# Masks by engine and head group in one attention, positions of the values product in another

## The diff under test

In the first attention the choice between TensorE and GpSimd now depends on the group too. Before, both halves of head j = 0 had their mask added by TensorE in every group (8 units of 32). Now that holds only in groups 0, 3, 7 and 11, in which GpSimd also makes masks; in the other twelve the second half of j = 0 (4 units of 32) goes to GpSimd. In the second attention the five pieces stand behind units 1, 4, 7, 10 and 13 of a phase instead of 3, 5, 7, 9 and 11; ScalarE takes the inverse rows at unit 14 instead of 13, VectorE scales the result at unit 15 instead of 14.

```diff
@@ biased_attention
-        SUMMED = HG - 1
...
-        by_pool = lambda u: place(u)[1] >= HG - SUMMED
-
-        sums_before = lambda it, u: it * 8 * SUMMED + sum(by_pool(x) for x in range(u))
+        def by_pool(it, u):
+
+            makes_masks = it == 0 or it % G == G - 1 and it < NBG - 1
+            _, j, half = place(u)
+            return j > 0 or half == 1 and not makes_masks
+
+        def sums_before(it, u):
+
+            return sum(by_pool(g, x) for g in range(it) for x in range(U)) + sum(by_pool(it, x) for x in range(u))
...
-                    if not by_pool(u):
+                    if not by_pool(it, u):
                         if g == 0 and j == 0:
                             pe.wait_ge(mask_made, r * KT + tile + 1)
                         for i in range(2):
...
@@ causal_attention
-        PIECES = (3, 5, 7, 9, 11)
+        PIECES = (1, 4, 7, 10, 13)
...
-                        if u % NU == 14:
+                        if u % NU == 15:
                             phase_before(it, u, first, take)
...
-                        if u % NU == 13:
+                        if u % NU == 14:
                             phase_before(it, u, first, take_inverse)
```

More of the change, by code:

```diff
@@ L386, in scores @@
                         mm = pe.matmul(psum[:, bank + i, :], q_pair[:, pair % 2, j, P * half:P * (half + 1)],
-                                       k_stack[:, g % 2, j, 512 * i:512 * (i + 1)], start=by_pool(u), stop=True)
+                                       k_stack[:, g % 2, j, 512 * i:512 * (i + 1)], start=by_pool(it, u), stop=True)
                     mm.then_inc(scored, 1)
@@ L447, in add_bias @@
                     need(dve, exped, number - 1)
-                    if by_pool(u):
+                    if by_pool(it, u):
                         dve.wait_ge(summed, sums_before(it, u) + 1)
```

## The program it belongs to

```python
# layer 2
scores = jnp.einsum('bhqd,bhkd->bhqk', q / math.sqrt(HEAD_DIM), k)
scores = scores + attention_bias                       # (4, 16, 1024, 1024)
scores = jnp.where(src_mask, -jnp.inf, scores.astype(jnp.float32))
probs = jax.nn.softmax(scores, axis=-1).astype(v.dtype)
ctx = jnp.einsum('bhqk,bhkd->bhqd', probs, v)
...
# layer 3
scores = jnp.einsum('bhqd,bhkd->bhqk', Q, K) / np.sqrt(D_HEAD)
scores = jnp.where(causal, scores, -jnp.inf)
attn = jax.nn.softmax(scores, axis=-1)
ctx = jnp.einsum('bhqk,bhkd->bhqd', attn, V)
```

## Where the time went without the edit

| | before |
|---|---|
| median of 3 runs (lowest, highest) | 4182.16 us (4180.64, 4186.59) |
| profiled execution, its own time / span | 4180.86 us / 4179.1 us |
| TensorE busy | 3962.9 us, 95% |
| VectorE / ScalarE / GpSimd busy | 62% / 50% / 32% |
| GpSimd's mask addition (L561) | x384, mean 2154 ns, 813.1 us |
| ScalarE's exponential, first attention (L508) | x512, mean 1152 ns |
| VectorE's bias addition, first attention (L454) | x512, mean 1212 ns |
| GpSimd's mask addition waiting for the bias DMA | 10.0 us |
| memory traffic in the slices of the first attention | 317 to 354 GB/s |

### Profiler output for the unedited kernel

How to read it: one execution, slowest core, us unless ns; L and a number is a source line. 1 busy time by engine, 2 the same in 40 slices (tenths; PEclk the granted TensorE clock), 3 DMA queues, 4 the chain that set the end, 5 groups by cost and what they waited for, 6 DMA issues and landing times. The chain is left out here.

```text
span 4179.1 us, 70280 instructions
## 1 busy us (share of the span) xinstructions
PE 3962.9 (95%) x25256; PEld 3031.6 (73%) x25320; DVE 2579.2 (62%) x4888; ACT 2074.8 (50%) x3792; POOL 1341.8 (32%) x1073
## 2 busy tenths in 40 slices
PE   5999899999999979999999999899999789999999
PEld 3777566666666658888888778666666568888887
DVE  8996788888888864333333434488888753333332
ACT  4342788888888852111111223588889721111211
POOL 2110788888798832222222100000000011111111
PEclk8999999999999989999999999999999989999999
DMA  6877999999999960101111288633343230000000
GB/s 219 300 280 286 354 335 331 339 331 333 342 328 338 317 206 26 35 31 31 31 33 44 95 303 296 221 140 133 122 148 111 92 106 31 31 31 31 31 31 21
DMA packets 388114, 714.66 MB, mean 171 GB/s; under 512 B 32164, under 2 KB 184740, under 8 KB 387768
## 3 DMA queue, kind: packets, MB, share of 16 engines
q1 hardware_dynamic: 385992, 708.32, 48.2%
q10 hardware_dynamic: 1776, 1.84, 0.1%
HBM read 517.07 MB, written 192.98 MB: 170 GB/s over the span
## 5 line engine op out<-in xcount | busy, mean ns | idle before, releaser
L2267 DVE TENSOR_TENSOR ff_act_l<-ff_act_full,ff_act_h 128x512 fp32r<-128x512 f32 x256 | 219.5, 857 | 992.9 <-POOL ff_act_h L2235 992.9
L561 POOL TENSOR_TENSOR bias<-bias,mask 128x1024 f32<-128x1024 f32 x384 | 813.1, 2154 | 12.2 <-DMA bias<-bias 10.0
L2201 ACT ACTIVATE ff_act_full<-psum,ff_b 128x512 f32<-128x512 f32 x256 | 176.6, 690 | 1249.6 <-PE psum L92 1249.6
L454 DVE CUSTOM_DVE_ANT_0 shifted<-psum,bias 128x1024 f32<-128x1024 f32 x512 | 620.6, 1212 | 51.4 <-PE psum L386 43.5
L508 ACT ACTIVATE weights<-shifted,least 128x1024 f32<-128x1024 f32 x512 | 590.0, 1152 | 70.4 <-DVE least L454 63.7
L2235 POOL TENSOR_SCALAR ff_act_h<-ff_act_full 128x512 fp32r<-128x512 f32 x256 | 163.8, 640 | 1249.9 <-ACT ff_act_full L2201 1249.9
L396 PE MATMUL psum<-ident,weights 128*128 128x128 f32 x4096 | 556.3, 279 | 2.9 <-ACT turned L516 1.5
L396 PEld LDWEIGHTS psum<-ident,weights 128*128 128x128 f32 x4096 | 445.2, 141 | 155.7 <-issue 132.8
L900 ACT ACTIVATE weights<-shifted,least 128x896 f32<-128x896 f32 (+7 forms) x512 | 395.4, 772 | 71.4 <-DVE least L842 64.5
L463 DVE COPY turned<-psum 128x512 f32<-128x512 f32 x512 | 352.5, 688 | 101.3 <-PE psum L396 101.3
L90 PE MATMUL psum<-ff_w_h,ff_act_h 128*128 128x512 f32 x1024 | 402.5, 393 | 1.5 <-DVE ff_act_l L2267 1.5
(11 more groups left out here) (297 smaller groups left out, 7325.2 us busy)
## 6 DMA issues: line engine op xcount, KB each, us to landing
bias<-bias SPq DMA_DIRECT2D x512, 512.0 KB, 5.8
k_stack<-k_stack_rows SPq DMA_DIRECT2D x128, 512.0 KB, 6.8
q_stack_rows<-out_h SPq DMA_DIRECT2D x128, 256.0 KB, 2.6
q_stack_rows<-out_l SPq DMA_DIRECT2D x128, 256.0 KB, 2.7
k_stack_rows<-out_h SPq DMA_DIRECT2D x128, 256.0 KB, 3.0
k_stack_rows<-out_l SPq DMA_DIRECT2D x128, 256.0 KB, 3.1
q_pair<-q_stack_rows SPq DMA_DIRECT2D x64, 512.0 KB, 6.6
q_stack<-q_stack_rows SPq DMA_DIRECT2D x64, 512.0 KB, 5.4
```

What stands on the lines that cost most here:

```text
L454: dve.tensor_tensor_reduce(out=shifted[:, u % 2, :], in0=psum[:, bank:bank + 2, :].rearrange("p b n -> p (b n)"), in1=bias[:, u % RING, :] ...
L561: pool.tensor_tensor(bias[:, u % RING, :], bias[:, u % RING, :], mask[:, tile, :], ALU.add).then_inc(summed, 1)
```

## Measured

Run time went down by 0.76%.

| | before | after |
|---|---|---|
| median (lowest, highest) | 4181.4 us (4179.54, 4186.59), 4 runs | 4151.09 us (4147.9, 4151.38), 4 runs |
| ratio, 95% interval | | 0.9924 [0.991, 0.9938] |
| profiled execution, its own time / span | 4180.86 / 4179.1 us | 4150.97 / 4149.2 us |
| VectorE's bias addition, first attention, mean | 1212 ns | 1211 ns |
| GpSimd's mask additions, mean | x384, 2154 ns | x432, 2156 ns |

The kernel is 30 us faster; 36 us had been forecast, in a range of 4124 to 4170 us. The two profiled executions can be cut where VectorE inverts the row sums, once a pair of query tiles or phase; that instruction sits at the same place of the order in both kernels.

The account below looks back on a forecast made before the run. TensorE was taken to bound both stages, with ScalarE limiting the second attention's gain; 16 us from the first attention and 20 us from the second made 36 us off 4182, so 4146 us, eight times in ten between 4124 and 4170.

Parts of the forecast that it names:

- First attention, the bound: First attention: TensorE is busy 67.79 us of 68, so work leaving its queue shortens the stage.
- First attention, the price of a mask product: First attention: a unit takes 1.82 us with the mask product, 1.44 without; 48 x 0.38 = 18 us leave TensorE.
- First attention, GpSimd keeps up: First attention: four more additions bring GpSimd to 66.4 us in some 67 a group; close, so 16 us gain taken.
- Second attention, the size: Second attention: spreading the pieces fills TensorE's gaps; ScalarE leaves 1.4 us a phase, 45 us in all; 20 us expected.
- somewhat under half: Second attention: pieces behind large units 4 and 10 meet a loaded TensorE and coupled engines, so 20 us of 45.
- The way to the other side: Pieces behind large units starve ScalarE, 64 x 0.5 = 32 us; GpSimd eats the first gain: 4205 us; slower 0.05.

## Looking back

### Why the prediction was right in its direction and promised 6 us too much

The forecast was 36 us faster, 16 us from the first attention and 20 us from the second. The kernel became 30 us faster: 4181.4 to 4151.1 us, ratio 0.9924 [0.991, 0.9938].

**The main causes.** There are two, independent of each other. In the first attention 48 mask products left TensorE, which is busy there all the time (67.79 us of 68), and the stage ended 12.0 us earlier; that part alone took the kernel to 4168.3 us, 13.3 us off. In the second attention a part of TensorE's work that can be cut in pieces was spread over the whole phase, so that it fills time in which TensorE had waited for other engines (2.59 us a group before, 1.31 us after), and a head group took 39.53 us instead of 40.82 us; that part alone took the kernel to 4164.6 us, 17.1 us off. The sum of the two, 30.4 us, is what the whole change gave, 30.3 us.

**First attention, the bound: right.** TensorE's queue set the pace, and ordinary groups went from 66.80 to 65.50 us.

**First attention, the price of a mask product: somewhat too high.** The prediction took 0.38 us, the difference between two units with and without it, start to start. Four units less shortened a group by 1.30 us, 0.325 us each, so 48 of them are worth 15.6 us and not 18. The 0.06 us between is in the unit that follows: behind a masked unit the transposes (L396) reach the next scores (L386) in 0.79 us and otherwise in 0.85 us, so part of the price is given back one unit later. The trace of the kernel before has it:

```profile
701.88 1.03 PE L396 MATMUL psum<-ident,weights 128*128 128x128 f32 x8
702.67 0.71 PE L386 MATMUL psum<-k_stack,q_pair 128*128 128x512 f32 x2
...
704.31 1.09 PE L396 MATMUL psum<-ident,weights 128*128 128x128 f32 x8
705.16 0.71 PE L386 MATMUL psum<-k_stack,q_pair 128*128 128x512 f32 x2
```

A difference of two single units was too short a ruler; the interval of a whole group is the right one. "TensorE: Matmul & The Clock Gate", Back-to-back issue gap, of the Trainium skill gives 216 ns for one isolated matmul of 512 columns at full clock and 131 ns for a sustained stream. An estimate for the two of a mask from that page is 0.43 us by the first figure and 0.26 us by the second; the trace's 0.325 us lies between.

**First attention, GpSimd keeps up: the step that failed.** The prediction compared GpSimd's work with the length of a group, 66.4 us in some 67 us, and held that making the masks does no harm because those groups keep their old split. Both numbers of the comparison were off. The 57.8 us that it started from are of a stretch that begins while masks are being made; an ordinary group of the kernel before has 54.4 us of 66.8. And a group that loses four mask products no longer takes 67 us but 65.5. The two errors nearly cancel: 54.4 + 8.6 = 63.0 us fit into 65.5, and 62.9 and 64.7 us were measured in two such groups. What the comparison misses is the order inside a group. GpSimd's work is not even within a group, and it runs six units ahead. In the last pair of each group that makes masks, it already adds the mask for the first units of the next group, where it now has one more: seven additions of 2.15 us, two masks of 1.05 us and two small steps of 1.0 us together are 18.2 us in a pair that takes 16.4 us. VectorE waited for it for 1.2 to 1.5 us, three times, TensorE then stood still for 3.4 us in all, and the group interval there rose to 67.47 us where the two masked units that had gone would have made it 66.15 us: 1.3 us lost three times, 4 us. With that one unit left on TensorE behind the masks, the wait was gone, the interval was 66.44 us, and the time from the first to the last inversion of the stage was 1034.8 us, 3.1 us less. So the stage gave 12 us where 16 were forecast: 2.4 us less by the price of a mask product (15.6 instead of 18), and 4 us lost to GpSimd where the forecast had set 2 aside. In ordinary groups the step held: GpSimd was busy for 96 to 99% of a group, and nobody waited for it.

**Second attention, the size: right, by luck; the reason given for it: wrong.** The time from the first to the last inversion fell by 19.1 us, some 15 intervals of 1.29 us, against 20 us forecast. The prediction took ScalarE for the tighter bound: in a phase of 20.5 us it leaves 1.4 us and TensorE 1.69 us. But a group has two unlike phases, and the prediction read one. The kernel before, the phase that it read and the one that follows:

```profile
2900.23:2920.76 20.53, 18.84 (x184) 14.02 (x181) 16.71 (x45) 19.13 (x45) 1.62 (x2) 1.00 0.22 65
2920.76:2941.05 20.29, 19.28 (x184) 14.02 (x180) 18.49 (x53) 17.51 (x42) 1.69 (x3) 1.00 0.52 196
```

Over both, ScalarE (the fourth) is busy 36.6 us of 40.82 and leaves 4.2 us, TensorE (the first) 38.1 us and leaves 2.7 us. So TensorE's own work was the tighter bound, 43 us over 16 groups; that this is close to the 45 us of the prediction is chance. After the change TensorE is busy 383 us of 400, 37.9 us of a group of 39.53, so that even without any wait at most 1.6 us a group are left.

The prediction then took somewhat under half, because two of the pieces stand behind large units. With all five pieces behind small units and the spacing less even, the group interval was 39.72 us, not shorter but 0.19 us longer: no cost of the place behind a large unit shows. With the pieces as dense as before, two units earlier, it was 40.68 us, and TensorE's waits for ScalarE's copies were as long as before (20.6 us in 400 against 18.6, and 5.1 with the change). So what pays is the reach over the whole phase, to unit 13 instead of 9 or 11, and the evenness of the steps matters little beside it. Pieces as dense as before that end at unit 13 were not tried, and that uneven steps hide a small cost of the large units is not excluded. Why half of the waiting stayed is open; what is left is mostly for VectorE's least values, 8.2 us of 13.3 in 400.

**The way to the other side.** The forecast named a loss of 0.5 us at each piece behind a large unit, and GpSimd eating the first gain, to 4205 us. Of the first nothing occurred, and GpSimd took 4 us of that gain. The sum does not come out either: 4182 us with 32 us lost, the first gain gone and the second kept is 4194 us, and with both gains gone 4214 us.

**What stays outside the account.** The stretch between the last inversion of the first attention and the first one of the second took 3.0 us more in the profile after than before (1188.7 against 1185.8 us). In the profiles with one part alone it took 1184.1 and 1190.2 us, and in the three other variants between 1186.7 and 1188.5 us. The difference is already there at TensorE's first score product of the second attention (2665.5 - 1509.2 = 1156.3 us before, 2656.4 - 1497.2 = 1159.2 us after), so it arises ahead of the place where the pieces were moved. No cause in the change was found. It hides about 3 us of the gain in the profiled execution and is nearly as large as the 4 us lost to GpSimd, which is why the intervals within a stage, which repeat to 0.1 us from profile to profile, carry the judgement.

### What to carry to other kernels

When work goes to an engine that runs ahead, add up its work over each short stretch of the order, with what it does ahead for the next group, and not over the whole group: 96 to 99% busy was harmless in ordinary groups, and 18.2 us in a stretch of 16.4 us cost 1.3 us each time. Read the busy shares over a whole period: one phase of two named the wrong engine as the tighter bound here. Work of the busiest engine that can be cut in pieces may pay when it is spread over the whole period: here that gave 1.1 us of 40.8 even with uneven steps, and even steps 0.2 us more. Measure in intervals of a repeated instruction, which here told 0.2 us in 40 us apart, while nine runs of the kernel before spread over 9 us.

### What the runs showed of the hardware

- More work on GpSimd slowed neither it nor VectorE. With 48 more additions and GpSimd at 94%, its addition took 2156 ns (2154 before), and VectorE's addition of scores and bias 1211 ns (1212). In the second attention, where GpSimd is busy for 8% of the time, VectorE's like instruction on 128x1024 took 1224 ns, no less. "SBUF — State Buffer", Who interferes with whom, of the Trainium skill says that a VectorE instruction with at most one SBUF input, outside its two-port modes, does not contend with GpSimd; VectorE's addition here has one input in PSUM and one in SBUF, and the trace agrees.
- A mask product of two matmuls of 512 bf16 columns ahead of the score products costs a busy TensorE 0.325 us for both at a granted clock of 1.00, the 2.4 GHz level, although its records last 379 ns each: records of TensorE overlap, so the price was read from distances between starts.
